# A two-layer adaLN block: gates as columns, earlier output weights, second modulation in the prologue

### What is the reference?

```python
mod = (silu(L0_c) @ L0_wmod).reshape(2, 6, 1, -1)       # per batch element
sa, ca, ga, sb, cb, gb = (mod[:, i] for i in range(6))
ga = (2 * (ga >= 0) - 1) * maximum(abs(ga), 0.25)        # gb likewise
h = layernorm(x) * (1 + ca) + sa
x = x + ga * scan_mixer(h)     # 32 heads of 128, conv of 4 taps, 8 B/C groups, gated,
                               # RMS norm over groups of 4 heads, norm_w, out_proj
h = layernorm(x) * (1 + cb) + sb
x = x + gb * experts(h)        # 8 experts, top 2, and a shared one
# layer 1: again mod from L1_c, L1_wmod, with ga, gb clamped in the same way
x = x + ga * topk_attention(layernorm(x) * (1 + ca) + sa)    # 128 heads, 32 highest or lowest keys
x = x + gb * experts1(layernorm(x) * (1 + cb) + sb)
```

### Which lines change?

The output weights of a group are issued in slot 4k+2; the first two heads of a group are scaled together in slot 4k+3, then one a slot. Layer 0's rest of the modulation, gates among it, is one set of column products in slot 17; the gates are clamped as columns (128x4) and spread to rows by four transposes of a broadcast column in slot 19, and ScalarE copies both gates at once. Layer 1's gates do the same, with the spread between the two transposes of the attention output, in place of two warming products. The second half-modulation runs whole in the prologue. In slots 2 to 4 the gate product goes ahead of the diagonal and state products. The waits follow.

```diff
-                if s % HG == HG - 1 and (h3 := head(s - 3)):
-                    n, hid = h3
+                if s % HG == 2 and (h2 := head(s - 2)):
+                    n, hid = h2
...
+        def weights_at(s):
+            h2 = head(s - 2)
+            if not h2 or h2[0] % HG == 0:
+                return []
+            return [head(m) for m in range(h2[0] - (h2[0] % HG == 1), h2[0] + 1)]
...
-                if h2 and s >= WO_ACT:
-                    n, hid = h2
+                for n, hid in weights_at(s) if s >= WO_ACT else ():
...
+            def second_modulation():
+                pe.wait_ge(q["d_rt"], 16 + 32 * KT)
+                pe.wait_ge(q["c_step"], 6)
+                modulation(1, lambda kt: wme[:, kt, :], range(4), bank[2][:, :], "modb_p")
+            def gates_spread(L, out):
+                pe.wait_ge(q["mods_done"], 3 + L)
+                for n in range(2 * KT):
+                    last = nc.tensor.transpose(out[:, n * P:(n + 1) * P], gcol[:, L, n:n + 1].to_broadcast([P, P]), ident)
+                last.then_inc(q["gmod_done"], 1)
...
             decay_sums()
+            second_modulation()
             first_products(0)
...
-                    second_modulation((0, 1), bank[5])
...
+                if h0 and s in GATE_FIRST:
+                    gate_product()
                 if h1:
...
-                if s in (2, 3):
-                    second_modulation((s,), bank[6][:, KT * (s - 2):])
...
-                    if n < 2:
-                        gate_rows(rest_of, scb, 3 * n, bank[7])
-                    else:
-                        modulation(0, rest_of, (1, 2), bank[7])
+                if s == GATES[0]:
+                    pe.wait_ge(q["d_wm"], 32)
+                    pe.wait_ge(q["c_evac"], 2 * G)
+                    modulation(0, lambda kt: wmr[:, kt, :], range(4), bank[7])
+                if s == GATES[1]:
+                    gates_spread(0, bank[7])
...
-                for n in range(2):
-                    gate_rows(lambda kt: wm1[:, kt, n], scb1, 0, bank[(2, 7)[n]])
+                modulation(1, lambda kt: wm1[:, kt, :, :].rearrange("p m n -> p (m n)"), range(2), bank[2], "gmod_done")
...
                     if kt == 0:
-                        keep_warm(WARM[8], bank[6][:, :])
+                        gates_spread(1, bank[4])
...
+            def gates_kept(L, out):
+                act.wait_ge(q["gmod_done"], 2 * L + 1)
+                nc.scalar.activation(gm[:, L].rearrange("p n d -> p (n d)"), out[:, :], ACT.Copy).then_inc(q["gm_done"], 1)
...
+            def gates_clamped(L):
+                gv, sg = gcol[:, L], gsign[:]
+                link(nc.vector.tensor_scalar(sg, gv, 0.0, 2.0, ALU.is_ge, ALU.mult))
+                link(nc.vector.scalar_tensor_tensor(out=gv, in0=gv, scalar=-1.0, in1=gv, op0=ALU.mult, op1=ALU.max))
+                link(nc.vector.tensor_scalar(gv, gv, 0.25, None, ALU.max))
+                nc.vector.scalar_tensor_tensor(out=gv, in0=sg, scalar=-1.0, in1=gv, op0=ALU.add, op1=ALU.mult)\
+                    .then_inc(q["mods_done"], 1)
...
-                if s in (GATES[0] + 2, GATES[0] + 3):
-                    clamp_gates(0, 0, (s - GATES[0] - 2,))
-                if s == GATES[2] + 1:
-                    take_modulation(1, bank[7])
-                if s in (H - 9, H - 7):
-                    clamp_gates(0, 1, ((s - H + 9) // 2,))
+                if s == GATES[0] + 1:
+                    take_modulation()
+                    gates_clamped(0)
```

More of the change, by code:

```diff
@@ L164, in build_block @@
         scb = ug[:, 0, 0:KT * P].rearrange("p (k n) -> p k n", n=P)
-        scb_sign = ug[:, 1, 0:D]
         scan.close()
@@ L173, in build_block @@
         wm1 = sb("wm1", [P, KT, 2, D])
-        scb1 = sb("scb1", [P, KT, P])
-        gate_sign = sb("gate_sign", [P, D])
+        gcol = sb("gcol", [P, 2, 2 * KT])
+        gsign = sb("gsign", [P, 2 * KT])
         w13_1 = sb("w13_1", [P, FT[1], D])
@@ L248, in build_block @@
         names = ("d_cst d_x d_c d_wm d_small d_rt d_wbc d_wbd d_wbe d_out "
-                 "modb_p modb_done modp_done gmod_done sc_done mods_done gm_done thc_done scb_done "
+                 "modb_p modb_done modp_done gmod_done sc_done mods_done gm_done thc_done "
                  "dve_seq pool_seq act_seq xh_done tr_done hT_done hts_done "
@@ L267, in build_block @@
         DRAIN = (7, 3, 0, 1)
+        GATE_FIRST = (2, 3, 4)
         GB = (2, 4, 0, 4)
-        GATES = (17, 18, 19)
+        GATES = (17, 19)
         TWO_BANKS = 20
@@ L423, in modulation @@
                 last.then_inc(q[done], 1)
-            def second_modulation(chunks, out):
+            def second_modulation():
                 pe.wait_ge(q["d_rt"], 16 + 32 * KT)
[L428 to L434, removed]
+                pe.wait_ge(q["c_step"], 6)
[4 more added lines that the diff above has]
+                    last = nc.tensor.transpose(out[:, n * P:(n + 1) * P], gcol[:, L, n:n + 1].to_broadcast([P, P]), ident)
                 last.then_inc(q["gmod_done"], 1)
@@ L548, in first_products @@
                 turn_keys(bank[3 if gq < 2 else 6])
+                if gq == 0:
+                    pe.wait_ge(q["modb_done"], 1)
                 meet(gq, bank[2 if gq < 2 else 4])
@@ L636, in scan_slot @@
                     else:
-                        pe.wait_ge(q["modb_done"], 2)
+                        pe.wait_ge(q["c_evac"], 2 * FIRST)
                     out_product(t, k, bank[6])
@@ L640, in scan_slot, with gate_product @@
                         square_sums(k)
+                def gate_product():
+                    n = h0[0]
+                    if n:
+                        pe.wait_ge(q["gs_done"], n)
+                    split_product(bank[1][:, :], lambda a, kt: w[a][:, (KT + kt) * P:(KT + kt + 1) * P],
+                                  lambda a, kt: hTs[:, a, kt, :]).then_inc(q["pg"], 1)
+                if h0 and s in GATE_FIRST:
+                    gate_product()
                 if h1:
@@ L644, in scan_slot @@
                     pe.wait_ge(q["M_done"], n + 1)
[L645 to L648, removed]
+                    if n < TWO_BANKS:
+                        if n:
+                            pe.wait_ge(q["yc_done"], n)
                     elif n == TWO_BANKS:
-                        pe.wait_ge(q["mods_done"], 2)
+                        pe.wait_ge(q["gm_done"], 1)
                     else:
@@ L665, in scan_slot @@
                     last.then_inc(q["ps"], 1)
[L666 to L671, removed]
+                if h0 and s not in GATE_FIRST:
+                    gate_product()
                 group_slot(s)
@@ L686, in _ @@
                 scan_slot(s)
-                if s == 2:
-                    pe.wait_ge(q["c_evac"], 2 * FIRST)
-                if s in (2, 3):
-                    second_modulation((s,), bank[6][:, KT * (s - 2):])
                 if s == H:
@@ L696, in _ @@
                         out_product(t, NG - 1, bank[DRAIN[t]], (0, 1))
[L697 to L702, removed]
-                    else:
-                        pe.wait_ge(q["gm_done"], n)
-                    rest_of = lambda kt: wmr[:, kt, :]
-                    if n < 2:
-                        gate_rows(rest_of, scb, 3 * n, bank[7])
-                    else:
-                        modulation(0, rest_of, (1, 2), bank[7])
+                if s == GATES[0]:
[4 more added lines that the diff above has]
+                    gates_spread(0, bank[7])
             def drain():
@@ L897, in heads @@
                 last.then_inc(q["a_v"], 1)
-                pe.wait_ge(q["scb_done"], 2)
-                for n in range(2):
-                    gate_rows(lambda kt: wm1[:, kt, n], scb1, 0, bank[(2, 7)[n]])
+                modulation(1, lambda kt: wm1[:, kt, :, :].rearrange("p m n -> p (m n)"), range(2), bank[2], "gmod_done")
                 pe.wait_ge(q["own_done"], 1)
@@ L934, in heads @@
                 pe.wait_ge(q["a_kc"], 1)
-                pe.wait_ge(q["gm_done"], 4)
+                pe.wait_ge(q["gm_done"], 2)
                 turned_marks(0, bank[1])
@@ L971, in exponents @@
                     last.then_inc(q["a_Q"], 1)
-                for name, n in (("a_pv", 4), ("a_qm", 1), ("a_kc", 1), ("gm_done", 4), ("a_cTc", 2)):
+                for name, n in (("a_pv", 4), ("a_qm", 1), ("a_kc", 1), ("gm_done", 2), ("a_cTc", 2)):
                     pe.wait_ge(q[name], n)
@@ L1219, in group_slot, with kept_modulation @@
                     keep_meet(gq, bank[7][:, :])
-            def kept_modulation(n, out):
-                act.wait_ge(q["modb_p"], (1, 3)[n])
+            def kept_modulation():
+                act.wait_ge(q["modb_p"], 1)
+                four = bank[2][:, 0:4 * KT].rearrange("p (c d) -> p c d", c=4)
                 for c in range(2):
-                    last = nc.scalar.activation(mods[:, 1, 2 * n + c],
-                                                out[:, KT * c:KT * (c + 1)], ACT.Identity, bias=float(c))
```

(53 more changed lines are left out.)

### What does the profiler show before the change?

The page is one execution under the profiler, slowest core; times in us unless marked ns, Lnnn a source line. Parts: engine busy times, 40 slices in busy tenths (PEclk is TensorE's granted clock), DMA queues, the critical chain, the costliest instruction groups (busy, mean ns, idle before and its releaser), DMA issues.

```text
span 446.1 us, 8481 instructions; the slowest of 8 cores (438.5 to 446.1 us)
## 1 busy us (share of the span) xinstructions
PE 395.2 (89%) x2883; PEld 278.9 (63%) x2883; DVE 373.3 (84%) x768; ACT 282.5 (63%) x657; POOL 282.9 (63%) x298
## 2 busy tenths in 40 slices
PE   6768788899999989989889899998889999978687
PEld 2345656568678567766666576867636656637556
DVE  2598987899999979968887998979877987698676
ACT  1278888989889887955668568876014232575522
POOL 1516456987887876975567777987798644810800
PEclk9699999999999998998999898999989999988789
DMA  7901051131241171241126732220065000010000
GB/s 173 309 32 53 26 133 55 49 135 56 57 134 47 49 235 50 65 122 52 48 96 179 281 95 73 71 71 1 2 209 216 1 0 2 0 45 12 2 1 12
DMA packets 20426, 36.26 MB, mean 81 GB/s; under 512 B 3872, under 2 KB 9760, under 8 KB 19744
## 3 DMA queue, kind: packets, MB, share of 16 engines
q1 hardware_dynamic: 20384, 35.73, 26.2%
HBM read 35.33 MB, written 0.39 MB: 80 GB/s over the span
## 4 chain that ended last, share of the span: by engine, by line
PE 43%; DVE 23%; ACT 12%; issue 8%; DMA 8%; POOL 3%; SPq 1%; ACTq 0%; POOLq 0%; DVEq 0%
PE bank L492 16%; DMA wB<-in_wob 7%; ACT rel L1287 4%; PE bank L580 3%; PE bank L809 3%; DVE OH L2096 3%; ACT xbuf L1275 3%; PE bank L654 3%; DVE ug L1680 2%; PE bank L663 2%; PE bank L625 2%; DVE u L1774 2%; DMA x_sb<-in_x 2%; PE bank L615 2%; DVE wk L2076 1%
## 5 line engine op out<-in xcount | busy, mean ns | idle before, releaser
L492 PE MATMUL bank<-hTs,wA 128*128 128x512 bf16 x384 | 94.8, 390 | 1.8 <-DVE u L1774 1.8
L1774 DVE SCALAR_TENSOR_TENSOR u<-bank,chn,u 128x511 f32<-128x511 f32 (+2 forms) x96 | 71.4, 744 | 1.4
L492 PEld LDWEIGHTS bank<-hTs,wA 128*128 128x128 bf16 x384 | 38.6, 101 | 40.0 <-issue 6.1
L2286 POOL TENSOR_TENSOR yb<-yv,gs 128x512 f32<-128x512 f32 x31 | 39.6, 1277 | 28.0 <-DVE yv L1800 27.2
L580 PE MATMUL bank<-wB,yb 128*128 128x256 bf16 x384 | 49.8, 279 | 0.0
L2304 POOL TENSOR_TENSOR yb<-yb 128x512 bf16<-128x512 f32 x31 | 32.6, 1050 | 26.2 <-ACT ysq L1312 20.9
L654 PE MATMUL bank<-Mm,xbuf 128*128 128x128 f32 x256 | 35.3, 281 | 8.4 <-DVE yv L1800 4.3
L580 PEld LDWEIGHTS bank<-wB,yb 128*128 128x128 bf16 x384 | 37.7, 98 | 6.4
L1287 ACT ACTIVATE rel<-csb,cs 128x128 f32<-128x128 f32 x128 | 41.4, 417 | 0.0
L2292 POOL TENSOR_TENSOR xbuf<-CT,Em 128x384 f32<-128x384 f32 x32 | 34.0, 1063 | 7.3 <-ACT Em L1284 7.2
L654 PEld LDWEIGHTS bank<-Mm,xbuf 128*128 128x128 f32 x256 | 31.6, 194 | 10.2 <-ACT xbuf L1263 5.0
(11 more groups left out here) (305 smaller groups left out, 952.7 us busy)
## 6 DMA issues: line engine op xcount, KB each, us to landing
wA<-in_win SPq DMA_DIRECT2D x32, 256.0 KB, 3.9
csb<-csd SPq DMA_DIRECT2D x32, 256.0 KB, 3.6
wB<-in_wob SPq DMA_DIRECT2D x8, 512.0 KB, 5.7
w<-in_w SPq DMA_DIRECT2D x2, 1664.0 KB, 12.3
w<-in_w SPq DMA_DIRECT2D x1, 2048.0 KB, 12.2
wbr<-in_wbc SPq DMA_DIRECT2D x1, 1024.0 KB, 11.2
yb<-in_wmod SPq DMA_DIRECT2D x4, 256.0 KB, 9.8
wbr<-in_wmod SPq DMA_DIRECT2D x1, 1024.0 KB, 6.9
```

Source lines behind the costliest of these rows:

```text
L492: last = nc.tensor.matmul(out, wpart(a, kt), hpart(c, kt), start=n == 0, stop=n == 5)
L1774: nc.vector.scalar_tensor_tensor(out=u[:, n % 2, d:S], in0=bank[0][:, 0:S - d], scalar=chn[:, hid, 3 - d:4 - d], in1=u[:, n % 2, d:S], op0 ...
L2286: nc.gpsimd.tensor_tensor(yb[:, n % 8, :], yv[:, n % 2, :], gs[:, n % 4, :], ALU.mult)\
```

### How fast was the old version?

| | |
|---|---|
| time, median of 3 runs | 447.63 us (446.82 to 448.18) |
| profiled execution, its own time | 447.94 us |
| its span, slowest core | 446.1 us (cores 438.5 to 446.1) |
| PE, DVE busy | 395.2 us (89%), 373.3 us (84%) |
| ACT, POOL busy | 282.5 us (63%), 282.9 us (63%) |
| chain: PE, DVE, ACT, issue, DMA | 43%, 23%, 12%, 8%, 8% |
| chain: DMA wB<-in_wob | 7% |
| landing of one load wB | 5.7 us median |
| TensorE idle ahead of the keys at 32.30 us | 3.42 us, ended by VectorE |
| PE L419 (modulation) in the scan at 66.07 and 74.27 us | 0.95 us each |

### What happened to the run time?

The edit saved 3.0% of the run time.

The kernel after took 434.0 us (median; 432.01 to 434.8), the kernel before 447.27 us beside it: a ratio of 0.970, with an interval of 0.966 to 0.974, so about 13 us less. The profiled execution's slowest core spans 432.9 us against 446.1. Some executions of a kernel fall in a slower state, in which the cores of one die show a lower granted clock; all times and ratios here are of the other runs.

The account below looks back on a forecast made before the run. It took TensorE as nearly full in the scan's first half, ScalarE in the second. Credits of 10 us for waits, 5 gates and 3 early, less 1 late, made 17 us: 431 us, range 425 to 439.

Parts of the forecast that it names:

- 10 for load waits: Scan's second half: ScalarE and VectorE waits for output-weight loads, 13.2 us in sum, of which 10 us are credited.
- 5 for gates: Scan's second half: gate columns make the wide VectorE clamps tiny; 5 us gained, against longer column and transposing passes.
- 3 early: Scan start: second modulation moves to a prologue gap, gate products fill TensorE's waits in slots 2 to 4; 3 us gained.
- less 1 late: Kernel's end: the gates' copy between the two attention transposes costs about 0.7 us, taken as 1 us lost.
- What sets a slot: Scan's second half: ScalarE is nearly full, with state decays and output-weight scaling; an undisturbed slot takes 6.74 us.
- all five waits: Output-weight loads: four ScalarE waits, 10.8 us, and one VectorE wait, 2.4 us; all should go.
- priced by its passes: Slot 17: 32 column passes cost about 3.7 us, from 1.84 us for 16.
- only the passes' own time costs: Slot 17, experiments' rival: the 32 passes cost only their own time; in pieces the kernel stays at 433 to 435 us.
- eight passes and about 1 us: Slot 19: spreading the gates takes eight transposing passes, by the column passes' price about 1 us.

### Why was the prediction right, and which terms were off?

The prediction gave 431 us, 425 to 439, from a sum of 17 us: 10 for load waits, 5 for gates, 3 early, less 1 late. The kernel took 434.0 us, about 13 us less than before. The two parts that it held for the largest are the ones that carry the gain. That the total came so near is in part luck: 3 us of the sum did not come, and a cost that it left out made slots 17 to 19 3.8 us longer, while the two large parts together gave about 16 us in a kernel of their own, where the sum had 15.

**The main cause, as measured.** VectorE and ScalarE waited 13.2 us for the loads of the output weights, and VectorE clamped rows of 128x256 in the middle of its slots. Putting only the weights' new order into the kernel before gave 438.8 us against 446.1; only the gate columns of layer 0, 440.4 (ratio 0.990, with an interval that touches 1); both together 432.14 against 448.5, ratio 0.964 where the full change has 0.970. Nothing else of the change is needed for the gain.

**What sets a slot: misread.** The prediction held ScalarE for the engine that is nearly full in the second half of the scan. In a slot without disturbance of the kernel before, TensorE shows busy for the whole 6.75 us, VectorE for 6.46 and ScalarE for 5.92 (length, then busy us and instructions of PE, PEld, DVE, ACT, POOL, then the clock, the DMA share and GB/s):

```profile
281.84:288.59 6.75, 6.75 (x51) 5.17 (x51) 6.46 (x13) 5.92 (x16) 6.05 (x7) 1.00 0.28 78
```

ScalarE's waits were on the chain all the same, so taking them away helped, but what is left is TensorE's slot, and passes or a lower clock on TensorE come on top of it. From slot 17 to slot 31 the kernel before lay 23.7 us above 14 such slots of 6.74 us; the kernel after still lies 12.1 us above them (106.47 us), 8.5 of these in slots 17 to 19.

**The load waits: right, with one half of the reason idle.** The prediction said that the load is issued a slot earlier and read a slot later, and that all five waits go. They went. But with the load put back to its old slot and only the reading left late, the kernel took 433.4 us, without waits: the later reading does it alone. A load that was in flight 5.7 us and cost up to 3.2 us of wait is covered by one more slot of 6.74 us. The issue moved by only 2.4 to 3.6 us against the slots, not by one; what it would do with the old reading was not tried. The credit of 10 us was 7.8 us alone: ScalarE's wait for VectorE at one line rose from 11.2 to 17.9 us while VectorE still did the wide clamps, and was 9.7 us when those went too.

**The gates: right in direction, with a cost left out.** 5 us were predicted, 4.5 us is the middle of an interval that touches no change. The clamps did become tiny: seven VectorE operations on columns of about 0.15 to 0.26 us. The modulation was priced by its passes, 3.7 us for 32; it took 3.6 to 4.6 us over the cores, and the granted clock fell from 1.00 during or behind it on every core, so that the next six products took 2.60 to 2.72 us in place of 1.46. This is the part of the gates' term that was mis-sized: slots 17 to 19 lost 3.8 us. On the slowest core the four sets of TensorE work right behind the passes took 7.0 us (2.72, 1.06, 1.49 and 1.73); the same sets at 1.00 take 4.4 (1.46, 0.60, 0.83 and 1.52), so 2.6 of the 3.8 us are the slower work itself. With the same 32 passes in four pieces between dense products the clock stayed at 1.00, slots 17 to 19 took 18.22 us in place of 21.98, and the kernel took 430.53 us, ratio 0.961. That only the passes' own time costs is ruled out with it. The spread of the gates to rows by transposes was counted as eight passes and about 1 us; it is four passes and took 0.60 us. The trace of before had a hint: behind its 16 column passes at 207.64 us, six products took 2.72 us.

**The early part: wrong.** The second half of the modulation moved from slots 1 to 3 into the prologue, and in slots 2 to 4 the gate product went ahead of others to fill TensorE's waits; the prediction counted 3 us for both. Alone these edits took 447.7 us against 446.1, no gain. They do bring slot 12 forward by 1.9 us, but a path with a load wait behind it only waits longer: the waits for the output weights grew from 13.2 to 16.9 us. In the full change those waits are gone, but there slot 6 starts 53.50 us after slot 0, against 52.73 before and 50.86 with the early edits alone; the two variants of the full change (load put back, passes in pieces) have 52.40 and 51.95. So most or all of the time won early is lost by slot 6 once the weights' new order stands beside it. At slot 5 TensorE waits 0.68 us for GpSimd's split of the input weights and then 2.22 us for ScalarE, and GpSimd had done two weight rows ahead of that split (1.19 us; one of 0.62 before). That the pair stands in the split's way can be read there; that it alone eats the gain was not tried.

**The end: small, as forecast, though for another reason.** From slot 31 to the end the kernel after is 1.8 us longer on its slowest core, where the prediction had 1 us for the copy of the gates in the attention. But of this 1.1 us are already there when the drain's own output products begin: 12.5 us after the decay rows of slot 31, against 11.4 before, with the clock of that core at 0.74 from 300 to 306.5 us. At the attention's big run of one-hot products (407.56 us before, 394.52 after) the lead is 13.04 us, at the end 13.2: the attention's change is neutral, or nearly.

**What stays open.** The clock falls behind the same 32 passes on eight cores of eight in the full change and on four of eight in the kernel with weights and gates alone. What ahead of them makes the difference was not isolated, so the passes in one block are not shown to bring the clock down by themselves; that the four pieces kept it up on all eight cores is. The kernel in four pieces and the kernel with weights and gates alone, timed beside the same kernel before, are also only 1.6 us apart (430.53 and 432.14), with intervals that overlap. The kernel with those two parts alone (0.960 to 0.968) and the full change (0.966 to 0.974) overlap at their edges and were timed apart, so whether the early part and layer 1's gates cost something in the full change is not settled either.

### What carries over to other kernels?

When an engine in program order waits for a load at the same place of every round, first try to read it later on that engine; look in the trace how far an earlier issue really moves it, here 2.4 to 3.6 us of a slot of 6.74. Look at the clock behind many single-column products before pricing them by their own time, and try them in pieces among dense ones. Ask which engine is busy through a whole undisturbed round, as that one sets what is left when the waits are gone. Time won ahead of a wait for something else is not won: take the wait first, and then measure the small edits.

### What did the runs show of the hardware?

A run of single-column passes keeps TensorE busy in the profile and yet was followed by a lower clock: in the kernel after, 32 passes for 3.6 to 4.6 us, then six products in 2.60 to 2.72 us in place of 1.46, on all eight cores. With only the output weights' new order and layer 0's gate columns put into the kernel before, the same block went with a lower clock on four cores of eight (0.91 against 1.00 over 181 to 201 us). Four sets of eight passes (about 0.95 us each) between dense products left it at 1.00 on all eight. The Trainium skill, "TensorE: Matmul & The Clock Gate", section "What's actually happening", says that "the default state is throttled, and activity releases the throttle"; the trace of the kernel after agrees in that dense products kept the clock up and the block of single-column passes did not, though with those two parts alone the same block left it at 1.00 on four cores.

The same clamp operation on 128x256 took three times as long inside the scan as at the end. All its instructions in the kernel before (duration in ns min/median/max, first and last start us):

```profile
L1664 DVE SCALAR_TENSOR_TENSOR gm<-ug,gm x2: 1377/1380/1384, 219.5 to 262.3; 128x256 f32<-128x256 f32 x2
L1664 DVE SCALAR_TENSOR_TENSOR gm<-gate_sign,gm x2: 425/426/426, 426.4 to 432.2; 128x256 f32<-128x256 f32 x2
```

At 219.5 us GpSimd was in a 1.32 us addition of two SBUF tiles that began at 219.27, and at 262.28 us in another that began at 262.05; at 426.4 us its last operation had ended at 423.87. The Trainium skill, "SBUF — State Buffer", section "Who interferes with whom", holds that VectorE with two SBUF inputs and GpSimd share a port as an exclusive lock, so that the second to start waits; these durations agree with that. No run moved GpSimd's additions away, so the cause is argued; measured is that clamps of 0.43 us with GpSimd idle took 1.38 us in the scan.
